# A graph kernel's first layer reordered: a ring of 12 buffers, work split between engines, a centred tail

**Profiler page.** The page is one execution under the profiler, slowest core; times in us unless marked ns, Lnnn a source line. Parts: engine busy times, 40 slices in busy tenths (PEclk is TensorE's granted clock), DMA queues, the critical chain, the costliest instruction groups (busy, mean ns, idle before and its releaser), DMA issues. The chain is left out here.

```text
span 505.0 us, 6319 instructions; the slowest of 8 cores (495.9 to 505.0 us)
## 1 busy us (share of the span) xinstructions
PE 427.4 (85%) x2141; PEld 319.8 (63%) x2141; DVE 384.3 (76%) x602; ACT 331.6 (66%) x512; POOL 238.1 (47%) x190
## 2 busy tenths in 40 slices
PE   4877858898896899999999999999988893983992
PEld 3555546676665578787878787878773673731661
DVE  7485499999935689999989898989974977826113
ACT  4467536898422588888888888888863861681321
POOL 4336346899911503566666666555664204181001
PEclk9998598999966699999999999999999996998798
DMA  6985000000000000101101111100010000000000
GB/s 174 276 143 107 19 1 1 0 1 0 2 0 1 0 21 23 22 22 22 22 22 21 23 21 23 20 16 15 17 42 1 0 1 1 1 1 0 0 1 21
DMA packets 14530, 13.95 MB, mean 28 GB/s; under 512 B 8802, under 2 KB 10018, under 8 KB 14498
## 3 DMA queue, kind: packets, MB, share of 16 engines
q1 hardware_dynamic: 12194, 7.25, 7.3%
q0 software_dynamic: 2304, 6.29, 5.4%
HBM read 15.34 MB, written 0.29 MB: 31 GB/s over the span
## 5 line engine op out<-in xcount | busy, mean ns | idle before, releaser
L1002 DVE TENSOR_TENSOR heads_PTl<-heads_T_ps,heads_PTh 128x512 fp32r<-128x512 f32 x128 | 84.9, 689 | 9.5 <-ACT heads_PTh L902 9.1
L254 POOL TENSOR_TENSOR first_y<-first_y,first_e 128x1024 f32<-128x1024 f32 x27 | 67.5, 2516 | 45.5 <-ACT first_e L478 45.1
L902 ACT ACTIVATE heads_PTh<-heads_T_ps 128x512 fp32r<-128x512 f32 x128 | 74.4, 596 | 21.6 <-PE heads_T_ps L826 19.7
L997 DVE CUSTOM_DVE_ANT_0 heads_neg<-heads_S_ps,program_mask 128x1024 f32<-128x1024 f32 x64 | 77.9, 1220 | 11.2 <-PE heads_S_ps L814 10.6
L911 ACT ACTIVATE heads_P<-heads_neg,heads_nmax 128x1024 f32<-128x1024 f32 x64 | 74.0, 1156 | 7.9 <-DVE heads_nmax L997 7.7
L826 PE MATMUL heads_T_ps<-program_ident,heads_P 128*128 128x128 f32 x512 | 76.5, 272 | 0.0
L814 PE MATMUL heads_S_ps<-heads_x_cols,heads_y_st 128*128 128x512 f32 x256 | 72.6, 409 | 3.1 <-DVE heads_y_st L964 2.0
L826 PEld LDWEIGHTS heads_T_ps<-program_ident,heads_P 128*128 128x128 f32 x512 | 63.5, 140 | 17.4 <-DVE heads_PTl L1002 0.6
L837 PE MATMUL heads_O_ps<-heads_PTh,heads_x_rows 128*128 128x512 f32 x128 | 61.6, 482 | 4.2 <-DVE heads_att L971 2.6
L814 PEld LDWEIGHTS heads_S_ps<-heads_x_cols,heads_y_st 128*128 128x128 f32 x256 | 48.6, 194 | 19.0 <-DVE heads_y_st L964 5.1
L837 PE MATMUL heads_O_ps<-heads_PTl,heads_x_rows 128*128 128x512 f32 x128 | 50.5, 395 | 0.0
(11 more groups left out here) (352 smaller groups left out, 812.3 us busy)
## 6 DMA issues: line engine op xcount, KB each, us to landing
program_adjT<-in_adjT_dram POOLq DMA_DIRECT2D x8, 512.0 KB, 8.0
heads_rB<-row_dram SPq DMA_DIRECT2D x16, 256.0 KB, 3.7
program_mask<-in_adj_dram POOLq DMA_DIRECT2D x8, 256.0 KB, 16.9
program_wT<-in_WhT_dram SPq DMA_DIRECT2D x2, 256.0 KB
program_w_twice<-in_L_gnn_Wh_dram SPq DMA_DIRECT2D x2, 256.0 KB
program_x<-in_x_dram SPq DMA_DIRECT2D x1, 256.0 KB, 2.8
first_y<-in_HT_dram SPq DMA_DIRECT2D x1, 256.0 KB, 4.5
first_raw_h<-in_H_dram SPq DMA_DIRECT2D x1, 256.0 KB, 5.4
```

What stands on the lines that cost most here:

```text
L254: pool.tensor_tensor(ys, ys, e[s % 4][:, :], ALU.add).then_inc(S["t_pool"], 1)
L902: act.activation(PTh[n % 4][:, :], t_bank(t_item(n // 8, n % 8))[:, :], ACT.Copy).then_inc(pt_hi, 1)
L997: dve.tensor_tensor_reduce(neg[i % 2][:, :], S_ps[r % 2][:, :], k.mask[:, i, :], -1.0, 3.0e38, ALU.add, ALU.min, nmax[:, i % 2, :]).then_i ...
L1002: dve.tensor_tensor(PTl[n % 4][:, :], t_bank(t_item(n // 8, n % 8))[:, :], PTh[n % 4][:, :].bitcast(F32), ALU.subtract).then_inc(pt_lo, 1)
```

**Timings so far.**

| what | before |
|---|---|
| time, median of 3 runs | 510.29 us (509.89 to 510.6) |
| the profiled execution: its own time; its span | 506.72 us; 505.0 us |
| mean granted TensorE clock, slowest core | 0.924 |
| VectorE forms y, 32 pairs: first and last start | 27.4 and 128.4 us |
| VectorE multiplies by the coefficients: first and last start | 45.0 and 138.0 us |
| VectorE, one y of 128x1024; one product | 1265 ns; 1205 ns |
| GpSimd, one addition of 128x1024, x27 | 2516 ns mean, 2398 ns median |
| TensorE, 160 to 360 us (heads): busy | 191.2 of 200 us |
| VectorE, 160 to 360 us: busy | 177.4 of 200 us |

**Reference program.**

```python
# first layer, behind h = x @ W
alpha = softmax(where(H.T > 0, leaky_relu(h @ a_node), NEG))
agg = einsum('ben,bnf->bef', alpha, h)
beta = sigmoid((h @ a_gn)[:, None, :] + (agg @ a_ge)[:, :, None])
all_he = elu(beta[..., None] * h[:, None] + (1 - beta[..., None]) * agg[:, :, None])   # E x N x F
industry = einsum('nm,bmf->bnf', adj / deg, x @ W_ind)
coefs1 = softmax(where(H > 0, attn_scores(elu(agg))[:, None, :], NEG))
g = einsum('bne,benf->bnf', coefs1, all_he)
coefs2 = softmax(attn_scores(stack([industry, g], axis=2)))
x = layernorm(x + einsum('bnk,bnkf->bnf', coefs2, stack([industry, g], axis=2)))
# second layer, for each of 8 heads
h = x @ W
s = where((h @ h.T) * graph == 0, NEG_INF, (h @ h.T) * graph)
out = softmax(s) @ h + b
```

**Change tried.** The first layer gets 12 y buffers, so the transposes start at step 11 instead of step 7 (then two pairs a step for six steps). The industry term is cut into pieces of at most eight large products, each between two spreads; its two halves are added by the product with `k.two` instead of on VectorE. The spread of coefficients goes ahead of the transposes. GpSimd takes the scaling of the coefficients, `kept` and `rest` (now 128 partitions, from the high and low parts, without the copy `coef_whole`) and `straight`; it adds 29 of the 32 pairs instead of 27. The products for the share and the gate's industry part come in the steps 32 and 33, ahead of the last transposes. x and both terms are centred ahead of the gate, so the normalization's own mean falls away; 0.5 + 0.5 tanh is folded into two other operations. In the heads both transposes of a slot are issued ahead of its two products, and in the last chunk the reciprocal row goes over TensorE and ScalarE instead of over DRAM. Not shown: the hidden rows `hT` are made later, `agg` is transposed for 128 partitions, half of the weights' squares are taken earlier.

```diff
+RING = 12
...
-        y, e = [sb(f"y{i}", [128, N]) for i in range(8)], [sb(f"e{i}", [128, N]) for i in range(4)]
+        y, e = [sb(f"y{i}", [128, N]) for i in range(RING)], [sb(f"e{i}", [128, N]) for i in range(4)]
...
@@ -248,13 +254,25 @@
...
+            pool.wait_ge(S["rweight_done"], 1)
+            pool.tensor_tensor(coef_rows[:, :, :], coef_rows[:, :, :], rweight[:, :].unsqueeze(2).broadcast_to([128, NT, EDGES]),
+                               ALU.mult).then_inc(S["coef_done"], 1)
             for s in by_pool:
-                ys = y[s % 8][:, :]
+                ys = y[s % RING][:, :]
                 pool.wait_ge(S["e_done"], s + 1)
                 pool.tensor_tensor(ys, ys, e[s % 4][:, :], ALU.add).then_inc(S["t_pool"], 1)
+                if s == 5:
+                    pool.wait_ge(S["coef_lo"], 1)
+                    pool.tensor_tensor(kept[:, :], coef[:, :].bitcast(F32), beta_whole[:, :], ALU.mult).then_inc(S["kept_done"], 1)
+                if s == 10:
+                    pool.wait_ge(S["kept_done"], 1)
+                    pool.tensor_tensor(rest[:, :], coef[:, :].bitcast(F32), kept[:, :], ALU.subtract).then_inc(S["rest_done"], 1)
+            pool.wait_ge(S["share_done"], 1)
+            pool.tensor_tensor(straight[:, :, :], rows[:, :, 0:F], share[:, :].unsqueeze(2).broadcast_to([128, NT, F]),
+                               ALU.mult).then_inc(S["straight_done"], 1)
...
+            def degrees(n, tiles):
+                for t in tiles:
+                    last = pe.matmul(g_ps[0:1, HALVES[n]], ones[:, 0:1], k.adjT[:, t, HALVES[n]], start=(t == 0), stop=(t == NT - 1))
+                return last
...
@@ -334,84 +376,88 @@
                 if s + 1 < PAIRS:
                     wait(pe, S["y_done"], s)
                     spread(beta_ps[(s + 1) % 2], s + 1, beta, S["beta_f"])
-                if s == 0:
-
-                    pe.wait_ge(S["v_lo"], 1)
+                if s == 1:
                     pe.wait_ge(S["ones_set"], 2)
                     pe.wait_ge(S["adjT_in"], 16 * NT)
-                    for ch in HALVES:
-                        for t in range(NT):
-                            last = pe.matmul(g_ps[:, ch], ones[:, :], k.adjT[:, t, ch], start=(t == 0), stop=(t == NT - 1))
-                    last.then_inc(S["deg_f"], 1)
-                if s == 1:
+                    degrees(0, range(NT))
+                if s == 2:
                     pe.wait_ge(S["coef_done"], 1)
                     pe.wait_ge(S["th_done"], 2)
                     for t in range(NT):
                         last = pe.transpose(coef_ps[0:EDGES, tile(t)], coef_rows[:, t, :], k.ident[:, :])
                     last.then_inc(S["coefT_f"], 1)
+                    degrees(1, range(4))
+                if s == 3:
+                    degrees(1, range(4, NT)).then_inc(S["deg_f"], 1)
+                if s == 5:
                     pe.wait_ge(S["deg_row_done"], 1)
                     for t in range(NT):
                         last = pe.transpose(g_ps[:, t:t + 1], deg_row[0:1, tile(t)], k.ident[0:1, 0:1])
                     last.then_inc(S["degT_f"], 1)
-                if s in (2, 3):
...
+                    sums(0, range(4, NT)).then_inc(S["sums_f"], 1)
+                if s == 8:
+                    pe.wait_ge(S["sums_done"], 2)
                     for t in range(NT):
-                        last = pe.matmul(g_ps[:, HALVES[s - 2]], v_hl[:, t, :, :].rearrange("p a c -> p (a c)"), k.adjT[:, t, HALVES[s - 2]],
-                                         start=(t == 0), stop=(t == NT - 1))
-                    last.then_inc(S["sums_f"], 1)
+                        last = pe.matmul(g_ps[:, F * t:F * t + F], sums_sb[:, tile(t)], k.two[:, :], start=True, stop=True)
+                    last.then_inc(S["sumsT_f"], 1)
+                j = s - 3
+                if 0 <= j < PAIRS:
+                    if j == 0:
+                        pe.wait_ge(S["coef_lo"], 1)
+                    elif j < PAIRS - 4:
+                        pe.wait_ge(S["part_done"], j)
+                    elif j < PAIRS - 2:
+                        pe.wait_ge(S["y_done"], j + 3)
+                    else:
+                        pe.wait_ge(S["part_done"], j - 1)
+                    spread(coef_target(j), j, coef, S["coef_f"])
                 j = s - FIRST_TURN
                 if j >= 0:
-                    for i in ([2 * j, 2 * j + 1] if j < 2 else [j + 2]):
+                    for i in ([2 * j, 2 * j + 1] if j < 6 else [s - 5]):
                         if i < PAIRS - 1:
                             pe.wait_ge(S["part_done"], i + 1)
                             turn(i, 0)
                             turn(i, 1).then_inc(S["turned"], 1)
-                j = s - 3
-                if 0 <= j < PAIRS - 2:
-                    if j == 0:
-                        pe.wait_ge(S["coef_lo"], 1)
...
-                    spread(coef_ps, j, coef, S["coef_f"])
-                if s == PAIRS:
-
-                    pe.wait_ge(S["y_done"], PAIRS)
-                    for j in (PAIRS - 2, PAIRS - 1):
-                        spread(beta_ps[j % 2], j, coef, S["coef_f"])
...
-                if s == 6:
+                if s == 10:
...
-
-            pe.wait_ge(S["part_done"], PAIRS - 2)
...
-            for t in range(NT):
-                last = pe.matmul(d_ps[:, t:t + 1], ti[:, tile(t)], half_av[:, 0:1], start=(t == 0), stop=False, skip_group_check=True)
-            last.then_inc(S["early_d"], 1)
...
+                if s == PAIRS:
+                    pe.wait_ge(S["part_done"], PAIRS - 4)
+                    pe.wait_ge(S["kept_done"], 1)
+                    for t in range(NT):
+                        last = pe.matmul(share_ps[:, t:t + 1], kept[:, tile(t)], ones_raw[:, 0:1], start=True, stop=True)
+                    last.then_inc(S["share_f"], 1)
+                if s == PAIRS + 1:
...
             for n in range(2):
                 pe.wait_ge(S["part_done"], PAIRS + n)
                 turn(PAIRS - 1, n).then_inc(S["turned"], 1)
+            pe.wait_ge(S["late_in"], 16 * 23)
+            pe.wait_ge(S["share_done"], 1)
+            square_of(0)
...
 
             for s in range(PAIRS + 4):
                 if s < PAIRS:
-                    wait(dve, S["turned"], s - 7)
+                    wait(dve, S["turned"], s - RING + 1)
                     dve.wait_ge(S["beta_f"], s + 1)
-                    dve.scalar_tensor_tensor(out=y[s % 8][:, :], in0=hT[:, :], scalar=agg[:, 0, s:s + 1],
+                    dve.scalar_tensor_tensor(out=y[s % RING][:, :], in0=hT[:, :], scalar=agg[:, 0, s:s + 1],
                                              in1=beta_ps[s % 2][:, :], op0=ALU.subtract, op1=ALU.mult).then_inc(S["y_done"], 1)
...
-                    dve.wait_ge(S["rweight_done"], 1)
-                    dve.tensor_tensor(coef_rows[:, :, :], coef_rows[:, :, :], rweight[:, :].unsqueeze(2).broadcast_to([128, NT, EDGES]),
-                                      ALU.mult).then_inc(S["coef_done"], 1)
...
                     dve.wait_ge(S["sumsT_f"], 1)
-                    dve.tensor_copy(ind_sum[:, :, :], G_tiles[:, :, 0, :]).then_inc(S["ind_summed"], 1)
-                    dve.wait_ge(S["ind_summed"], 1)
-                    dve.tensor_tensor(ind_sum[:, :, :], ind_sum[:, :, :], G_tiles[:, :, 1, :], ALU.add).then_inc(S["ind_summed"], 1)
-                    dve.wait_ge(S["ind_summed"], 2)
...
-                if s == 9:
-                    dve.wait_ge(S["coef_copied"], 1)
-                    dve.tensor_tensor(kept[:, :], coef_whole[:, :], beta_whole[:, :], ALU.mult).then_inc(S["kept_done"], 1)
-                if s == 11:
-                    dve.wait_ge(S["kept_done"], 1)
-                    dve.tensor_tensor(rest[:, :], coef_whole[:, :], kept[:, :], ALU.subtract).then_inc(S["rest_done"], 1)
+                    dve.tensor_tensor(ind_rows[:, :, :], g_ps[:, 0:512].rearrange("p (t f) -> p t f", t=NT),
+                                      rdeg[:, :].unsqueeze(2).broadcast_to([128, NT, F]), ALU.mult).then_inc(S["ind_done"], 1)
...
-            for n in range(2):
-                t = slice(4 * n, 4 * n + 4)
-                dve.wait_ge(S["g_done"], n + 1)
...
+            dve.wait_ge(S["g_done"], 2)
+            dve.reduce_sum(total_g[:, :], g_rows, axis=AX_X).then_inc(S["summed"], 1)
+            centred(total_ind, ind_rows[:, :, :], ind_rows[:, :, :], 2)
+            centred(total_g, g_rows, g_part, 3)
+            dve.wait_ge(S["centred"], 3)
+            dve.tensor_tensor(diff, ind_rows[:, :, :], g_part, ALU.subtract).then_inc(S["diff_done"], 1)
+            dve.tensor_tensor(xg, k.x[:, :, :], g_part, ALU.add).then_inc(S["xg_done"], 1)
+            dve.wait_ge(S["diff_done"], 1)
+            dve.wait_ge(S["xg_done"], 1)
+            dve.scalar_tensor_tensor(out=level, in0=diff, scalar=0.5, in1=xg, op0=ALU.mult, op1=ALU.add).then_inc(S["level_done"], 1)
...
```

(89 more changed lines are left out.)

168 lines of the change are left out of this document (93 added, 75 removed).

**Effect.** The kernel now needs 4.9% less time.

The kernel after takes 484.43 us (483.93 to 485.96) beside 510.09 us of the kernel before in the same session: the ratio is 0.9506, with a 95% interval of 0.9477 to 0.9534. That is 25.7 us, or 5% less. The spans of the eight cores went from 495.9 to 505.0 us to 477.1 to 482.5 us.

A forecast was written before the change was run, and what follows sets the result against it. The prediction took the first layer to be bound by the order of work between engines, and TensorE to be busy 191 of 200 us in the heads. Savings of 18, 4 and 2 us sum to 24: 486 us, range 475 to 498.

The forecast's parts named there:

- bound by the order of work between engines and not by one engine: First layer's pairs: undisturbed VectorE steps of 2.33 us would need 75 us for 32, yet 111 us pass.
- 18 us from the loop: First layer's pair loop: it ends near 121 us instead of 139, 18 us saved.
- the drain: End of the pair loop, given 6 us; the heads' drain was counted within the 2 us for the heads.
- The first product: Start of products in the pair loop: freed earlier, at about 38.5 us instead of 44.97 us.
- The claim that GpSimd has room: Pair loop: GpSimd's 29 additions at 2.4 us and three further operations, some 76 us, fit in the loop.
- 4 us saved: Behind the loop: last transposes about 3 us, early centring nearly 2 us, less 1 us for the squares.
- the squares: Behind the loop: squares put ahead of the gate give back 1 us.
- The order's term: Behind the loop: last transposes no longer stand behind the share and the gate's products, about 3 us saved.
- The step on the centring: Behind the loop: early centring takes nearly 2 us off the end.
- 2 us, from ScalarE's waits for transposes and the drain: Heads: paired transposes only shorten ScalarE's short waits, 19.7 us in all, most refilling nothing else; 2 us with the drain.
- The way to be slower that I had named: Heads: TensorE's new order makes products and next scores late by 0.4 us in 64 slots, 26 us, ending at 513 us.

**Why the prediction was right, and which terms were mis-sized.**

The forecast was 486 us, in a range of 475 to 498; 484.4 us were measured, 25.7 less than before. The main cause was named as it is: the first layer's pair loop, from the first y to the last product, takes 96.5 us instead of 111.3 on the slowest cores of the two profiles (95.4 to 96.6 instead of 108.4 to 111.3 on all of them). The forecast called the loop bound by the order of work between engines and not by one engine. That is half of it: VectorE is busy 97.5 us of the loop before and 83.5 after, but idle 13.7 and 13.0. What the loop gained is work taken off VectorE, part of which had been stretched by GpSimd running beside it (`kept` took 3.02 us before, and an operation of its kind takes 1.22 while GpSimd is idle); the new order keeps VectorE's idle time from growing. The runs split this:

- **The industry term in pieces.** With the pieces joined again, and nothing else, the kernel lost 6.5 us, and VectorE was idle 19.2 us of the loop instead of 13.0: a long block of TensorE makes the next spread late, and VectorE stood 2.36 and 2.99 us behind such blocks. A third wait, 1.88 us for transposed sums, goes with a granted clock of 0.50 to 0.58 during them; on the one core with 1.00 there it was 0.20 us. This is the largest part that a run isolates.
- **`kept` and `rest` off VectorE.** Put back, these two operations on the coefficients cost 4.6 us, and VectorE is busy 87.6 us of the loop instead of 83.5. Such an operation takes 2.95 us beside a GpSimd addition and 1.22 us without.
- **The ring of 12.** Alone in the kernel before it saved 2.4 us, not the 6.07 us of the wait that it removed. Without that wait VectorE waits 2.22 us at the same step for a spread behind the industry term's tanh, and the 6.07 us were those of a core with a clock of 0.50 there; the other seven waited 2.9 to 4.1 us. The medians of the loop over eight cores, 109.0 us before and 108.6 with the ring, show only 0.4 us.

With 0.4 to 2.4 us for the ring these three add up to 11.5 to 13.5 of the loop's 14.8 us; since two were undone in the kernel after and one was done alone in the kernel before, the sum is a rough check. What else came off VectorE (two additions, the scaling of the coefficients, two operations on the industry sums) no run isolates. I had forecast 18 us from the loop. The step that was too small is the drain, the last four of the 32 products: I gave it 6 us, and from the end of the product before them, 115.8 us, to that of the last, 124.5, it takes 8.7, of which 1.68 us is a wait for a spread behind the gate's products. With these products put back behind the loop, it ended 1.8 us earlier: I had given their new place no cost there. The first product came at 39.9 us instead of the forecast 38.5. The claim that GpSimd has room held: its 29 additions took 69.7 us.

**Behind the loop** I had forecast 4 us saved: 3 from moving the share and the gate's products ahead of the last transposes, nearly 2 from centring x and both terms ahead of the gate, less 1 for the squares, which no run isolates. From the last product to the normalized x it got 7.6 us shorter on the slowest cores. The order's term was near: with the products put back behind the last part the kernel lost 2.5 us, 4.6 in this stretch less the 1.8 in the loop. The step on the centring failed: with the centring put back behind the gate the kernel was 0.8 us faster, within the interval, and the stretch 0.1 us shorter on all eight cores, so it is worth nothing. Its wide operations run beside GpSimd's mask work at 1.4 to 1.5 us instead of 0.69, and end 1.5 us after the gate's tanh. I had counted what it takes off the end and not what it puts ahead. What is left, some 3 us, goes with the granted clock, which had no term in my sum. In the kernel before, on three cores, the slowest among them, it was 0.50 while the gate's first four products ran; they took 3.78 us and the stretch 21.8 to 22.2. On the other five it was 0.88 to 1.00, and the same instructions took 1.98 to 2.23 us and the stretch 18.0 to 18.6. After, it is 1.00 on all eight. So the clock's price is shown by the cores of one kernel; which part of the change keeps it up stays open. The ring alone does not: with it the clock was 0.50 there on seven cores. And with the products put back it was 0.85 to 1.00 on all eight, so their place alone does not lower it.

**In the heads** I had forecast 2 us, from ScalarE's waits for transposes and the drain. In the two profiles the score tiles take 3.5 us less and the drain 2.0 us more, 1.5 us in all; with the heads of before behind the new first layer the kernel took 5.1 us more. The tiles are about 3 us faster on every core, and the waits for transposes fell from 19.7 to 13.3 us, so the mechanism fits; that these waits make the 3 us was not tried by itself. The way to be slower that I had named, later products in each slot for 26 us, did not come. What I mis-sized is the drain. With the last row over DRAM again the cores take 20.6 to 26.7 us from the start of the last score tile to that of the last addition, and VectorE waits 4.00 us for that row on one of them; with the replacement they take 21.0 to 22.6 us. Why the way over DRAM took longer on some cores was not tried.

So the total was met with terms that were off in both directions: the loop 3 us too high, the stretch behind it 4 too low, and the heads about right by the two profiles and 3 too low by the run. That it came within 2 us is partly luck.

**What to carry to other kernels.**

When the steps of a loop take half as long again as its fullest engine needs undisturbed (111 us for 75 here), look at two things: how long that engine's operations take beside another engine, and whether long blocks stand on the in-order engine that feeds it. Taking `kept` and `rest` off the fullest engine and cutting the blocks between the feeds were each worth more here than the deeper ring. Before moving work early to take it off the end, look what runs beside it there, since two engines that were never busy together may now be. And read a stretch on all cores: the slowest one sets the time, and one core of a profile can show a clock or a drain that the others do not have.

**What the runs showed of the hardware.**

An addition or product of 128 x 1024 with both inputs in SBUF took VectorE 1.22 us while GpSimd was idle and 2.95 to 3.38 us where a GpSimd addition had begun up to 0.5 us before it, with the lost time inside the instruction's own duration and no idle time in the trace; products with one input in PSUM stayed at 1.2 us beside the same additions. The granted clock differed between cores that ran the same program at the same step: 0.50 on three cores before and 0.88 to 1.00 on five while the gate's products ran, at a price of 3 to 4 us in a stretch of 18 to 22. The transfer of one row from DRAM to 128 partitions (256 KB) took a median of 3.7 to 7.2 us on the cores of the kernel before and 4.4 to 7.4 us on those of the kernel after; what makes it differ between cores was not tried.
